# Vision-transformer layer with experts on one core: the lead-in of the projection stage is rearranged

## Chip, cores and metric

The kernel runs on one core of a Trainium2 chip. The metric is device time in microseconds: 1963.33 us, the median of 3 runs (1961.17 to 1964.43). The profiled execution took 1961.83 us, its span in the trace is 1959.8 us.

## The reference

64 images become 64 x 197 tokens of 192 numbers; one attention layer with 8-bit fake quantisation follows, then a mixture of 8 experts. What this case touches lies behind the attention: the quantised output projection, the residual, a layer norm, and the gate that gives each token its two experts.

```python
h = L0_tok(x)                                       # [64, 197, 192]
out = softmax(fq(q) @ fq(k).T * scale) ...          # attention heads
h = h + fq(out) @ fq(w_proj).T + b_proj             # projection and residual
z = layernorm(h)
logits = gelu(z @ w1 + b1) @ w2 + b2                # the gate
topv, topi = top_k(softmax(logits), 2)              # two experts of 8
moe = sum over the two experts of  weight * (gelu(z @ down + db) @ up)
h = h + layer_norm(z + moe, gamma, beta)
```

## The kernel before

The program is a row of blocks of code that all five engines enter together. The last one (`last_stages`, line 2536) holds four stages that run one after the other on every engine: `project`, `plan`, `experts`, `finish`. Before it lie the token embedding, the normalisation, one pass over all scores for their maxima, and the attention itself, which leaves its output, transposed, in two tensors named channels_t.

`project` (line 1591) goes through the 12608 tokens in 24 blocks of 512 and one of 320; `blocks` (line 1536) writes out the first four blocks and the last, and loops over the others four at a time. Each engine has its own function, in which the work of a block stands in `body`, and nothing but semaphores orders them:

- DVE (VectorE) quantises the attention's output of the next block (o_int, lines 1800 to 1805, "oq"), adds projection and residual (line 1894), takes mean and variance (1899, 1905), 1/deviation (1912) and -mean/deviation (1915), and two blocks later ranks the eight logits of each token (`choose`, 1813 to 1850) and makes the row in the expert lists where the token goes (`index`, 1857 to 1862).
- PE (TensorE) has per block eight matmuls of the projection (`output`, 1741 and 1742), eight transposes of the normalised rows (1788, 1789), the gate's first layer (`gate`, 1749 and 1750), its second (`logits`, 1756) and a count by triangular matrices (`count`, 1764 to 1768), from which `index` gets its positions.
- ACT (ScalarE) takes the square root (1705) and the gate's Gelu (1698), which lie in two function tables, normalises the rows into z_rows_a (1716), copies them to z_rows_b (1723), and brings the transposed rows from PSUM (1726, 1727).
- POOL (GpSimd) sends the rows of each block into the expert lists in DRAM: eight indirect DMAs of 128 rows (1687), called scatters below. It waits for `index` of the block.
- SP loads rows of h and, in blocks 1 to 3, the experts' weights.

z_rows_a, z_rows_b and the indices have four buffers, so that ACT may write block n only when the scatters of block n-4 have landed.

In front of block 0 there is a lead-in. POOL sets constants (`start` of `plan`, 1963 to 1966, and 1666 to 1677; semaphore "init" counts eight of them). DVE sets the rows of ones, quantises block 0, and splits the projection's bias, three rows of 192, into three bf16 parts, one in each row (1869 to 1877; "bch" counts its steps, each waits for the one before). PE waits for both counts before its first projection.

`experts` begins with SP, which loads tiles of the lists (line 2122) only when every scatter has landed.

Of the kernel before, what the change touches and what calls it, by code (L numbers as in the profile page):

```python
# [19 lines left out]
F32 = mybir.dt.float32  # L20
BF16 = mybir.dt.bfloat16
# [9 lines left out]
D = 192  # L31
# [1516 lines left out]
def is_block(n, values):  # L1548
    return isinstance(n, int) and n in values
# [41 lines left out]
def project(p, c):  # L1591
# [18 lines left out]
    brow, w1a, w1b, w2, b1, b2 = p.brow, p.w1a, p.w1b, p.w2, p.b1, p.b2  # L1610
    hid = p.sb("gate_hidden", [GATE, BLK], F32, c)
    place = p.sb("sum_places", [128, 2, 4 * (NBLK + 1)], F32, c)
    gt = p.sb("greater", [128, 4, EXP, EXP], F32, c)
    eq = p.sb("equal", [128, 4, EXP, EXP], F32, c)
    lower = p.sb("lower_index", [128, EXP, EXP], F32, c)
    rank = p.sb("rank", [128, 4, EXP], F32, c)
    sel = p.sb("chosen_ab", [128, 2, 4, EXP], F32, c)
    selm = p.sb("chosen_value", [128, 2, 4, EXP], F32, c)
# [5 lines left out]
    idf = p.sb("row_index_f", [128, 8], F32, c)  # L1624
    inside = p.sb("row_is_inside", [128, 1], F32, c)
    upper = p.sb("strict_upper", [128, 128], BF16, c)
    ones = p.sb("ones_b", [128, 128], BF16, c)
    pp = p.ps("proj", [128, 2, 512], F32, c)
    pt = p.ps("z_tp", [128, 2, 512], F32, c)
# [1 line left out]
    pl = [p.ps(f"gate_l{k}", [128, 4, EXP], F32, c) for k in range(2)]  # L1631
    pc = p.ps("counts", [128, 4, EXP], F32, c)
    (init, bch, yo, oq, pj, h2s, sts, ags, rs, rcp, zs, zbs, zt, ztc, gh, hs, lg, ra, chosen, tick_h, added, pre, rb,
     tick_v, tick_p, wts, nms) = p.sems(
        p.ctx, "f", "init bch yo oq pj h2s sts ags rs rcp zs zbs zt ztc gh hs lg ra chosen here added pre rb "
        "tick_v tick_p wts nms")
    h_in = p.sems(p.ctx, "f", "h_in0 h_in1 h_in2 h_in3")
    h2_out = p.sems(p.ctx, "f", "h2_out0 h2_out1 h2_out2 h2_out3")
    sent = p.sems(p.ctx, "f", "sent0 sent1 sent2 sent3")
# [5 lines left out]
    def sync(sp):  # L1645
# [16 lines left out]
            weights(n)  # L1662
        blocks(sp, body, Z)

    def gpsimd(pool):
        pool.memset(p.lg[:], 0.0).then_inc(init, 1)
        pool.memset(p.nmr2[:], 0.0).then_inc(init, 1)
        pool.memset(p.rstd2[:], 0.0).then_inc(init, 1)
        pool.memset(ones[:], 1.0).then_inc(init, 1)
        pool.memset(lower[:], 1.0).then_inc(init, 1)  # L1670
        pool.iota(place[:].rearrange("p a (n t) -> p a n t", t=4), pattern=[[YROWS, 2], [BLK, NBLK + 1], [1, 4]], base=0, channel_multiplier=4,
                  allow_small_or_imprecise_dtypes=True).then_inc(init, 1)
        pool.wait_ge(init, 6)

        pool.affine_select(out=upper[:], in_=ones[:], compare_op=ALU.is_gt, fill=0.0, base=0,
                           pattern=[[1, 128]], channel_multiplier=-1).then_inc(init, 1)
        pool.affine_select(out=lower[:], in_=lower[:], compare_op=ALU.is_gt, fill=0.0, base=0,
                           pattern=[[1, EXP], [-1, EXP]], channel_multiplier=0).then_inc(init, 1)
        pool.wait_ge(init, 8)
        def body(n, s, i, nt):  # L1680


            pool.wait_ge(zbs, n + 1)
            need_apart(pool, rb, RB * (n + 1), tick_p)
            for a, z in enumerate((za, zb)):
                for t, rows in tiles(nt):
                    pool.indirect_dma_start(p.zs[:, :], bass.IndirectOffsetOnAxis(ap=idx[0:rows, s, 4 * a + t:4 * a + t + 1], axis=0),  # L1687
                                            z[0:rows, s, t, :], None).then_inc(sent[s], 16)
        blocks(pool, body, Z)

    def scalar(act):
        act.wait_ge(p.gate_in, 96)
        act.wait_ge(init, 8)

# [35 lines left out]

    def tensor(pe):
        pe.wait_ge(p.gate_in, 96)
        pe.wait_ge(bch, 10)
        pe.wait_ge(init, 8)

        def output(n, s, nt):
            s = s % 2
# [35 lines left out]

        def body(n, s, i, nt):
            first = isinstance(n, int) and n == 0
            if not first:
                gate(n - 1, 128)
            if nt == 128:

                output(n + 1, (s + 1) % Z, 128)  # L1780
            if not first:
# [15 lines left out]
    def vector(dve):  # L1797
# [63 lines left out]
            need(dve, sent[s], 128 * i)  # L1861
            dve.tensor_copy(idx[:, s], idf[:]).then_inc(rb, 1)  # L1862

        link = make_link(dve, bch)
        link(dve.memset(oq1[D1:KB], 1.0))
        quantise(0, 0, BLK)
        dve.wait_ge(p.gate_in, 96)
        rows = slice(D1, KB)
        link(dve.tensor_scalar(brow[rows], brow[rows], p.col(C_ISOUT, D1, KB), None, ALU.mult))
        for j in range(3):  # L1870
            link(dve.tensor_copy(bpart[rows, j], brow[rows]))
            if j < 2:
                link(dve.tensor_tensor(brow[rows], brow[rows], bpart[rows, j], ALU.subtract))
        link(dve.tensor_scalar(bpart[rows, 3], bpart[rows, 0], p.idf[rows, D1:D1 + 1], None, ALU.mult))
        link(dve.scalar_tensor_tensor(out=bpart[rows, 3], in0=bpart[rows, 1], scalar=p.idf[rows, D1 + 1:D1 + 2],
                                      in1=bpart[rows, 3], op0=ALU.mult, op1=ALU.add))
        link(dve.scalar_tensor_tensor(out=p.wp1[rows], in0=bpart[rows, 2], scalar=p.idf[rows, D1 + 2:D1 + 3],
                                      in1=bpart[rows, 3], op0=ALU.mult, op1=ALU.add))
        link(dve.reduce_sum(inside[:], p.idf[:, 0:LASTP], axis=AXL.X))
        link(dve.memset(seen[:], 0.0))  # L1880
        link(dve.memset(za[:, :, :, D:ZW], 0.0))
# [654 lines left out]
def last_stages(p, mid):  # L2536
# [19 lines left out]
    with ExitStack() as c:  # L2556
        finish_sync, finish_gpsimd, finish_tensor, finish_scalar, finish_vector = finish(p, c)
        with nc.Block() as block:  # L2558
# [6 lines left out]

            @block.gpsimd
            def _(pool):
                plan_start(pool)
                project_gpsimd(pool)
                experts_gpsimd(pool)  # L2570
                finish_gpsimd(pool)
# [45 lines left out]
```

## Time and profile before

| | |
|---|---|
| median of 3 runs | 1963.33 us |
| profiled execution / its span | 1961.83 / 1959.8 us |
| attention ends, last block of code begins | about 1204 us |
| first projection on PE | 1210.51 us |
| first scatter / last scatter | 1241.26 / 1505.05 us |
| first load of an expert tile | 1508.21 us |
| busy share of the span | PE 77%, DVE 73%, ACT 70%, POOL 55% |

Times in rows are microseconds from the span's start. In a row of the timeline the start and the duration come first, then engine, line, operation, output<-inputs and shapes; the bracket holds the time that the engine sat idle before it and who ended that. A row with x4 is four instructions merged, with the time from the first's start to the last's end. The busy shares say little here: the stages have different limits, and the stage in question is some 300 us of the whole.

### The profile page before, as it was taken

To read this page: it belongs to the slowest core of one execution; us is meant where nothing else is said; L and a number is where in the kernel's file an instruction comes from. 1 tells how busy PE (TensorE), PEld (TensorE's weight loads), DVE (VectorE), ACT (ScalarE), POOL (GpSimd) and SP (SyncE) were. 2 spreads that over 40 slices of the span, in tenths; PEclk is the share of its full clock that TensorE was granted. 3 is DMA by queue.
4 is the path that set the end of the run, shared out by engine and by line. 5 is a ranking of instruction groups with operands and counts; after the bars stand their busy time and mean duration, and the time that the engine had idled before them with its cause. 6 is when DMAs were issued, how large, how long until landed. Compare 5 with 4: busy or idle time off the path is not lost. (4 is left out here: it accounts for less than half of the span.)

```text
span 1959.8 us, 49622 instructions
## 1 busy us (share of the span) xinstructions
PE 1505.1 (77%) x12363; PEld 1003.9 (51%) x12364; DVE 1424.8 (73%) x3564; ACT 1375.6 (70%) x3779; POOL 1083.4 (55%) x1959
## 2 busy tenths in 40 slices
PE   5999989956565655663688885888881999997686
PEld 5999974411111111111344443555441998887586
DVE  3555567988888888897466666788885777775588
ACT  1333338579999989996799995777661776665685
POOL 2333336645454545552455553577776788887564
PEclk9999988955555555555555555555555999999798
DMA  8564410022222222221644544444433555555695
GB/s 317 230 264 184 169 58 1 1 78 78 78 77 78 77 78 77 81 90 39 145 145 148 150 143 138 140 158 157 154 127 109 135 140 140 142 147 145 227 334 198
DMA packets 128139, 263.30 MB, mean 134 GB/s; under 512 B 28308, under 2 KB 71587, under 8 KB 123496
## 3 DMA queue, kind: packets, MB, share of 16 engines
q1 hardware_dynamic: 99568, 202.16, 32.4%
q0 software_dynamic: 19840, 39.17, 5.6%
q10 hardware_dynamic: 8596, 20.52, 2.9%
q8 instruction: 41, 0.67, 0.1%
q14 instruction: 94, 0.77, 0.1%
HBM read 149.17 MB, written 108.01 MB: 131 GB/s over the span
## 5 line engine op out<-in xcount | busy, mean ns | idle before, releaser
L1071 ACT ACTIVATE exps_summed<-s,neg_shift 128x197 f32<-128x197 f32 x928 | 383.4, 442 | 32.2 <-POOL neg_shift L925 28.9
L1097 DVE TENSOR_REDUCE score_max<-s 128x788 f32 (+3 forms) x320 | 283.7, 889 | 14.8 <-PE s L1009 7.2
L1472 ACT ACTIVATE exps<-st,scalars 128x788 f32<-128x788 f32 (+1 forms) x320 | 246.5, 898 | 16.0 <-PE st L1381 15.9
L2138 POOL DMA_INDIRECT expert_sums<-y_tile,row_places x216 | 219.7, 1017 | 59.5 <-issue 27.9
L401 PE MATMUL mm<-w_tok,x_transposed 128*128 128x192 f32 x1176 | 209.3, 328 | 1.0 <-ACT x_transposed L361 1.0
L1071 ACT ACTIVATION_READ_ACCUMULATOR exps_summed<-s,neg_shift (+1 forms) x928 | 205.5, 221 | 0.0
L361 ACT COPY x_transposed<-tp 128x768 f32<-128x768 f32 x98 | 78.2, 799 | 176.9 <-PE tp L393 176.9
L401 PEld LDWEIGHTS mm<-w_tok,x_transposed 128*128 128x128 f32 x1176 | 190.7, 192 | 1.4 <-ACT x_transposed L361 1.4
L1292 POOL TENSOR_SCALAR probs<-exps 128x788 bf16<-128x788 f32 (+1 forms) x160 | 130.3, 821 | 101.6 <-ACT exps L1472 101.5
L385 POOL TENSOR_SCALAR x_patches<-x_tile 128x768 f32<-128x768 f32 x98 | 81.8, 835 | 188.3 <-PE tp L393 172.5
L1009 PE MATMUL s<-k_int,qk_int 16*128 16x197 bf16 x768 | 98.6, 354 | 103.5 <-ACT exps_summed L1071 86.8
L1292 DVE TENSOR_SCALAR probs<-exps 128x788 bf16<-128x788 f32 (+1 forms) x160 | 94.2, 588 | 106.7 <-ACT exps L1472 73.8
L925 POOL TENSOR_TENSOR neg_shift<-score_max,neg_alpha 128x4 f32<-128x4 f32 (+1 forms) x320 | 64.4, 201 | 184.5 <-DVE score_max L1097 162.3
L2231 ACT ACTIVATE g<-dn,down_bias 128x256 f32<-128x256 f32 x216 | 90.9, 471 | 69.3 <-PE dn L2180 65.5
L1687 POOL DMA_INDIRECT listed_rows<-z_rows_a,row_index x100 | 104.2, 1042 | 63.7 <-DVE row_index L1862 33.5
L1017 PE MATMUL s<-k_int,qk_int 16*64 16x197 bf16 x768 | 59.6, 369 | 96.7 <-ACT exps_summed L1071 96.5
L1082 DVE TENSOR_SCALAR qkv_y<-pqk,scalars 128x394 f32<-128x394 f32 (+1 forms) x192 | 116.5, 607 | 17.8 <-POOL v_slots L913 16.8
L1009 PEld LDWEIGHTS s<-k_int,qk_int 16*128 16x128 bf16 x768 | 26.3, 106 | 190.0 <-ACT exps_summed L1071 134.9
L497 DVE TENSOR_TENSOR h_rows_all<-mm,posb 128x192 f32<-128x192 f32 x98 | 35.0, 358 | 119.8 <-PE mm L401 119.8
L1687 POOL DMA_INDIRECT listed_rows<-z_rows_b,row_index x100 | 99.9, 999 | 30.5 <-issue 27.1
L1381 PE MATMUL st<-q_shifted,k_ones 32*128 32x197 bf16 x768 | 78.8, 347 | 42.3 <-ACT exps L1472 28.9
L2194 PE MATMUL up<-up_hi,g_hi 128*128 x432 | 106.4, 246 | 2.1 <-ACT y_tile L2238 1.6
(418 smaller groups left out, 4631.4 us busy)
## 6 DMA issues: line engine op xcount, KB each, us to landing
x_tile<-in_x SPq DMA_DIRECT2D x21, 1792.0 KB, 11.0
z_tile<-listed_rows SPq DMA_DIRECT2D x108, 196.0 KB
v_ints<-v_slots SPq DMA_DIRECT2D x32, 480.0 KB, 2.5
v_slots_in<-v_ints SPq DMA_DIRECT2D x32, 480.0 KB, 3.7
q_ints<-qk_int SPq DMA_DIRECT2D x32, 295.5 KB, 2.6
k_ints<-k_int SPq DMA_DIRECT2D x32, 295.5 KB, 2.6
q_shifted<-q_ints SPq DMA_DIRECT2D x32, 295.5 KB, 3.7
k_ones<-k_ints SPq DMA_DIRECT2D x32, 295.5 KB, 4.4
```

Of the source, the lines that this page charges most:

```text
L385: pool.tensor_scalar(xs[:, w % 2, :].rearrange("p (f w) -> p f w", w=PATCH), src, 1.0, 0.0, ALU.mult, ALU.add).then_inc(xs_ready, 1)
L401: last = nc.tensor.matmul(mm[t % 2][:, 0:D], xt[:, t % 2, k * ROWS:(k + 1) * ROWS], w_tok[:, k, :], start=(k == 0), stop=(k == KCH - 1))
L1009: ins = nc.tensor.matmul(o[:, 2 * b + m, 0:SEQ], qk[lo:lo + HD, s, g, m * SEQ:m * SEQ + 128], kk[lo:lo + HD, s, g, m * SEQ:(m + 1) * SEQ], ...
L1071: act.activation(gone[:, w % 2, k], ps[(turn + w) % 3][:, k, 0:SEQ], ACT.Exp, scale=alpha, bias=nb[:, s, to:to + 1], accum_out=p.lsum[:, b ...
L1082: dve.tensor_scalar(y[:, f % 2, 0:w], pqk[:, f % 2, 0:w], p.col(C_CQK if f < GRP else C_CV), p.col(C_MQ), ALU.mult, ALU.add).then_inc(y_re ...
L1097: dve.tensor_reduce(columns(m, u), src, op=ALU.max, axis=AXL.X).then_inc(max_done, 1)
L1292: eng.tensor_scalar(pr[:, s, at(u):at(u) + size(u), 0:SEQ], ex[:, v % 4, 0:size(u)], 1.0, 128.0, ALU.mult, ALU.add).then_inc(sem, 1)
L1472: act.activation(ex[:, v % 4, 0:size(u)], src, ACT.Exp, scale=alpha, bias=p.col(C_LNSA)).then_inc(e_ready, 1)
L1687: pool.indirect_dma_start(p.zs[:, :], bass.IndirectOffsetOnAxis(ap=idx[0:rows, s, 4 * a + t:4 * a + t + 1], axis=0), z[0:rows, s, t, :], N ...
L2138: pool.indirect_dma_start(p.yD[:, :], bass.IndirectOffsetOnAxis(ap=to[:, k, t:t + 1].bitcast(U32), axis=0), y[:, k, t, :], None, bounds_ch ...
L2194: last = nc.tensor.matmul(pu[b][:, t, 0:D], v[:, k % G, m, rows], w[:, cols], start=first, stop=(m == 1 and w is p.ul))
L2231: act.activation(g[:, k % 2, m], pd[k % 2][:, m], ACT.Gelu, scale=1.0 / WSCALE, bias=p.db[:, bass.ds(e * 2 + m, 1)]).then_inc(gs, 1)
```

## The change

1. The split of the bias moves from DVE to POOL, as a function that stands ahead of everything else that POOL does in this block of code. In place of three parts and their selection it takes nine instructions on three rows.
2. DVE's lead-in begins with the quantisation; the rows of ones follow behind it. PE waits for nine steps of the bias and for the ones, and for POOL's constants only ahead of its first transposes.
3. ACT takes one square root of a constant ahead of its waits, so that the table of roots is loaded there.
4. In blocks 0 to 2 PE takes the next block's projection ahead of the gate of the block before.
5. The tensors greater, equal and lower_index become bf16.

```diff
-    gt = p.sb("greater", [128, 4, EXP, EXP], F32, c)
-    eq = p.sb("equal", [128, 4, EXP, EXP], F32, c)
-    lower = p.sb("lower_index", [128, EXP, EXP], F32, c)
+    gt = p.sb("greater", [128, 4, EXP, EXP], BF16, c)
+    eq = p.sb("equal", [128, 4, EXP, EXP], BF16, c)
+    lower = p.sb("lower_index", [128, EXP, EXP], BF16, c)
...
+    def bias_rows(pool):
+        rows = slice(D1, KB)
+        over = lambda a: a.broadcast_to([KB - D1, D])
+        link = make_link(pool, bch)
+        link(pool.tensor_tensor(later[rows], p.idf[rows, D1 + 1:D1 + 2], p.idf[rows, D1 + 2:D1 + 3], ALU.add))
+        pool.wait_ge(p.gate_in, 96)
+        link(pool.tensor_tensor(brow[rows], brow[rows], over(p.col(C_ISOUT, D1, KB)), ALU.mult))
+        for j, mask in enumerate((later[rows], p.idf[rows, D1 + 2:D1 + 3])):
+            link(pool.tensor_copy(bpart[rows, j], brow[rows]))
+            link(pool.tensor_tensor(bpart[rows, j], bpart[rows, j], over(mask), ALU.mult))
+            link(pool.tensor_tensor(brow[rows], brow[rows], bpart[rows, j], ALU.subtract))
+        link(pool.tensor_copy(p.wp1[rows], brow[rows]))
...
     def scalar(act):
+        act.activation(root[:], p.col(C_EPS), ACT.Sqrt)
         act.wait_ge(p.gate_in, 96)
         act.wait_ge(init, 8)
...
         pe.wait_ge(p.gate_in, 96)
-        pe.wait_ge(bch, 10)
-        pe.wait_ge(init, 8)
+        pe.wait_ge(bch, 9)
+        pe.wait_ge(ones_in, 1)
...
             first = isinstance(n, int) and n == 0
-            if not first:
+            early = is_block(n, [0, 1, 2])
+            if early:
+                output(n + 1, (s + 1) % Z, 128)
+            if first:
+                pe.wait_ge(init, 8)
+            else:
                 gate(n - 1, 128)
-            if nt == 128:
+            if nt == 128 and not early:
                 output(n + 1, (s + 1) % Z, 128)
...
-        link = make_link(dve, bch)
-        link(dve.memset(oq1[D1:KB], 1.0))
         quantise(0, 0, BLK)
-        dve.wait_ge(p.gate_in, 96)
-        rows = slice(D1, KB)
-        link(dve.tensor_scalar(brow[rows], brow[rows], p.col(C_ISOUT, D1, KB), None, ALU.mult))
-        for j in range(3):
-            link(dve.tensor_copy(bpart[rows, j], brow[rows]))
-            if j < 2:
-                link(dve.tensor_tensor(brow[rows], brow[rows], bpart[rows, j], ALU.subtract))
...
+        dve.memset(oq1[D1:KB], 1.0).then_inc(ones_in, 1)
+        link = make_link(dve, tick_s)
         link(dve.reduce_sum(inside[:], p.idf[:, 0:LASTP], axis=AXL.X))
...
             @block.gpsimd
             def _(pool):
+                p.bias_rows(pool)
                 plan_start(pool)
```

The line `dve.wait_ge(init, 8)` ahead of DVE's block 0, and the same wait on ACT, stay as they were.

PE in the program before, from the end of block 0's transposes (z_tp) to block 1's: gate_h is the gate's first layer of block 0, proj the projection of block 2, gate_l the logits of block 0.

```order
L1788 MATMUL z_tp<-ident_f,z_rows_a 128x128
L1789 MATMUL z_tp<-ident_f,z_rows_a 64x128
L1749 MATMUL gate_h<-z_t,gate_w1a 96x512
L1750 MATMUL gate_h<-z_t,gate_w1b 96x512
L1741 MATMUL proj<-w_proj_q,o_int 128x192
L1742 MATMUL proj<-w_proj_q,o_int 128x192
...
L1756 MATMUL gate_l<-gate_w,gate_hidden 128x8 x4
```

The same place on PE in the changed program (1811 and 1812 are the transposes, 1767 and 1768 the gate, 1759 and 1760 the projection, 1774 the logits):

```order
L1811 MATMUL z_tp<-ident_f,z_rows_a 128x128
L1812 MATMUL z_tp<-ident_f,z_rows_a 64x128
L1759 MATMUL proj<-w_proj_q,o_int 128x192
L1760 MATMUL proj<-w_proj_q,o_int 128x192
...
L1767 MATMUL gate_h<-z_t,gate_w1a 96x512
L1768 MATMUL gate_h<-z_t,gate_w1b 96x512
L1774 MATMUL gate_l<-gate_w,gate_hidden 128x8 x4
```

The projection of block 2 has moved ahead of the gate of block 0, and nothing stands between the gate and the logits any more; the same holds one block later.

POOL at the head of this block of code, in the changed program; the program before begins at the row of tile_number, and its first instructions behind that are the same.

```order
L1671 TENSOR_TENSOR later_rows<-ident_f 3x1
L1673 TENSOR_TENSOR b_proj_rows<-b_proj_rows,scalars 3x192
L1675 CAST b_proj_parts<-b_proj_rows 3x192
L1676 TENSOR_TENSOR b_proj_parts<-b_proj_parts,later_rows 3x192
L1677 TENSOR_TENSOR b_proj_rows<-b_proj_rows,b_proj_parts 3x192
L1675 CAST b_proj_parts<-b_proj_rows 3x192
L1676 TENSOR_TENSOR b_proj_parts<-b_proj_parts,ident_f 3x192
L1677 TENSOR_TENSOR b_proj_rows<-b_proj_rows,b_proj_parts 3x192
L1678 CAST w_proj_q<-b_proj_rows 3x192
L1974 IOTA tile_number 1x108
L1975 MEMSET pad_rows 128x392
```

Nine instructions have come in ahead of the eleven that POOL's "init" count is made of or waits behind.

## Rows read from the trace of the kernel before

**Rows 1.** Timeline, POOL and SP: first, a late and the last scatter, first tile load.

```profile
1241.26 1.23 POOL L1687 DMA_INDIRECT listed_rows<-z_rows_a,row_index  x1 [33.52 <-DVE row_index L1862]
...
1490.11 3.10 POOL L1687 DMA_INDIRECT listed_rows<-z_rows_b,row_index  x1 [0.30 <-issue]
...
1505.05 0.91 POOL L1687 DMA_INDIRECT listed_rows<-z_rows_b,row_index  x1 [0.30 <-issue]
1508.21 20.01 SPq L2122 DMA_DIRECT2D z_tile<-listed_rows  x13
```

**Rows 2.** Waits of POOL: total us, times, longest.

```profile
POOL listed_rows L1687 <- DVE row_index L1862: 36.9, 12, 33.5
```

**Rows 3.** The scatters by their line: duration ns minimum/median/maximum.

```profile
L1687 POOL DMA_INDIRECT listed_rows<-z_rows_a,row_index x100: 907/963/2959, 1241.3 to 1500.2; - x100
```

**Rows 4.** Groups by line and form, the scatters: busy us, mean ns.

```profile
L1687 POOL DMA_INDIRECT listed_rows<-z_rows_a,row_index x100 | 104.2, 1042 | 63.7 <-DVE row_index L1862 33.5 <-issue 30.2
L1687 POOL DMA_INDIRECT listed_rows<-z_rows_b,row_index x100 | 99.9, 999 | 30.5 <-issue 27.1 <-DVE row_index L1862 3.4
```

**Rows 5.** Timeline of the lead-in on POOL, DVE and PE.

```profile
1203.81 0.22 POOL L1963 IOTA tile_number<- 1x108 f32 x1 [9.76 <-POOLq L1295]
...
1205.02 0.51 DVE L1800 TENSOR_SCALAR o_y<-channels_t,scalars 128x512 f32<-128x512 f32 x1
1205.19 0.46 POOL L1667 MEMSET neg_mean_rstd<- 128x100 f32 x1
...
1205.99 0.21 POOL L1669 MEMSET ones_b<- 128x128 bf16 x1
...
1207.37 0.37 POOL L1677 TENSOR_SCALAR_AFFINE_SELECT lower_index<-lower_index 128x64 f32<-128x64 f32 x1
...
1210.51 0.32 PE L1741 MATMUL proj<-w_proj_q,o_int 128*128 128x192 bf16 x1 [8.25 <-DVE w_proj_q L1877]
...
1212.16 1.39 DVE L1894 SCALAR_TENSOR_TENSOR h_rows_out<-proj,scalars,h_rows_in 128x192 f32<-128x192 f32 x4 [0.83 <-PE proj L1742]
```

**Rows 6.** POOL's arithmetic by line and form, in other stages: busy us, mean ns.

```profile
L925 POOL TENSOR_TENSOR neg_shift<-score_max,neg_alpha 128x4 f32<-128x4 f32 x256 | 52.0, 203 | 174.1 <-DVE score_max L1097 151.9 <-ACT exps_summed L1071 11.6 <-issue 9.9
...
L2345 POOL TENSOR_TENSOR y_rows<-h_in,beta 128x768 f32<-128x768 f32 x24 | 43.6, 1817 | 0.1
...
L913 POOL TENSOR_TENSOR v_slots<-v_ends,end_rows 128x192 bf16<-128x192 bf16 x64 | 32.0, 521 | 5.2 <-POOL v_ends L907 4.5
...
L888 POOL TENSOR_SCALAR v_slots<-qkv_y 128x192 bf16<-128x192 f32 x64 | 21.4, 353 | 3.8 <-issue 2.2 <-DVE qkv_y L1082 0.7
```

**Rows 7.** Waits of POOL for its own last instruction.

```profile
POOL v_slots L913 <- POOL v_ends L907: 4.5, 24, 0.2
```

**Rows 8.** Timeline of block 0: the root's table on ACT, and the reciprocal on DVE that needs the root.

```profile
1215.23 1.28 ACT L1705 ACT_TABLE_LOAD   x1 [21.04 <-DVE mv L1905]
...
1216.86 0.18 DVE L1912 RECIPROCAL rstd<-deviation 128x4 f32<-128x4 f32 x1 [0.17 <-ACT deviation L1705]
```

**Rows 9.** Timeline of blocks 1 and 2 on PE, and who it waits for.

```profile
1222.30 2.02 PE L1749 MATMUL gate_h<-z_t,gate_w1a 128*96 128x512 f32 x2 [1.15 <-ACT z_t L1727]
1222.46 0.41 DVE L1805 TENSOR_SCALAR o_int<-o_y 64x512 bf16<-64x512 f32 x1
...
1226.21 0.35 PE L1741 MATMUL proj<-w_proj_q,o_int 128*128 128x192 bf16 x1
...
1226.31 0.68 ACT L1698 ACTIVATE gate_hidden<-gate_h,gate_b 96x512 f32<-96x512 f32 x1 [2.56 <-PE gate_h L1750]
...
1227.47 1.76 PE L1756 MATMUL gate_l<-gate_w,gate_hidden 96*128 96x8 f32 x8
...
1232.18 2.02 PE L1749 MATMUL gate_h<-z_t,gate_w1a 128*96 128x512 f32 x2 [1.15 <-ACT z_t L1727]
...
1238.96 0.19 PE L1764 MATMUL counts<-chosen,strict_upper 128*128 128x32 bf16 x1
```

**Rows 10.** Busy time of the engines in 50 us of the stage, then granted clock.

```profile
1250.00:1300.00 50.00, 43.50 (x156) 24.18 (x155) 43.58 (x169) 35.48 (x62) 38.37 (x39) 0.50 0.47 156
```

More of the change, by code:

```diff
@@ L1626, in project @@
     upper = p.sb("strict_upper", [128, 128], BF16, c)
+    later = p.sb("later_rows", [128, 1], F32, c)
+    root = p.sb("root_table", [128, 1], F32, c)
     ones = p.sb("ones_b", [128, 128], BF16, c)
@@ L1633, in project @@
     (init, bch, yo, oq, pj, h2s, sts, ags, rs, rcp, zs, zbs, zt, ztc, gh, hs, lg, ra, chosen, tick_h, added, pre, rb,
-     tick_v, tick_p, wts, nms) = p.sems(
+     tick_v, tick_p, wts, nms, ones_in, tick_s) = p.sems(
         p.ctx, "f", "init bch yo oq pj h2s sts ags rs rcp zs zbs zt ztc gh hs lg ra chosen here added pre rb "
-        "tick_v tick_p wts nms")
+        "tick_v tick_p wts nms ones_in tick_s")
     h_in = p.sems(p.ctx, "f", "h_in0 h_in1 h_in2 h_in3")
@@ L1663, in sync @@
         blocks(sp, body, Z)
+    def bias_rows(pool):
[10 more added lines that the diff above has]
+        link(pool.tensor_copy(p.wp1[rows], brow[rows]))
+    p.bias_rows = bias_rows
     def gpsimd(pool):
@@ L1862, in index @@
             dve.tensor_copy(idx[:, s], idf[:]).then_inc(rb, 1)
-        link = make_link(dve, bch)
-        link(dve.memset(oq1[D1:KB], 1.0))
         quantise(0, 0, BLK)
-        dve.wait_ge(p.gate_in, 96)
-        rows = slice(D1, KB)
-        link(dve.tensor_scalar(brow[rows], brow[rows], p.col(C_ISOUT, D1, KB), None, ALU.mult))
-        for j in range(3):
-            link(dve.tensor_copy(bpart[rows, j], brow[rows]))
-            if j < 2:
-                link(dve.tensor_tensor(brow[rows], brow[rows], bpart[rows, j], ALU.subtract))
[L1874 to L1878, printed above, removed]
+        dve.memset(oq1[D1:KB], 1.0).then_inc(ones_in, 1)
+        link = make_link(dve, tick_s)
         link(dve.reduce_sum(inside[:], p.idf[:, 0:LASTP], axis=AXL.X))
```

## The prediction

> **What bounds the kernel now.** I read the waits of POOL first, then the timeline from 1200 us to 1530 us, then the line of the scatters. The page's chain that ended last is of no use here, it shows only the last steps of the last stage. Nothing of the change lies outside the projection stage, so the question is what sets the end of that stage. SP's first tile load of the experts stands at 1508.21 us, 2.25 us behind the end of the last scatter (1505.05 + 0.91) [rows 1]. POOL waits for an index 12 times, 36.9 us in all, and 33.5 of these are the wait ahead of the first scatter [rows 2]; so in the other eleven it loses 3.4 us together, about the 0.30 us that it spends between any two scatters [rows 1]. From 1241.26 us to 1505.96 us it therefore sends without a break: 200 scatters, 264.7 us. The median scatter takes 0.963 us [rows 3], the sum of all is 104.2 + 99.9 = 204.1 us [rows 4]. PE, DVE and ACT are busy for 43.5, 43.6 and 35.5 of 50 us [rows 10], but each of them only has to stay ahead of POOL. The stage is the start of the first scatter plus 264.7 us: what the change is worth is how much earlier or later the first index comes, and whether a scatter gets longer or shorter.
>
> **The lead-in.** Before, DVE starts block 0 at 1212.16 us, held by PE, whose first projection waits for the bias until 1210.51 us; 1.65 us lie between [rows 5]. POOL's constants are done at 1207.37 + 0.37 = 1207.74 us and hold nobody. Now POOL does the bias first. It enters the block at 1203.81 us and needs 3.93 us for its constants [rows 5].
>
> Price of the nine new instructions, which the trace doesn't show in this shape. A tensor_tensor of f32 takes 0.203 us for 4 columns and 1.817 us for 768, so 2.11 ns a column and 0.60 us for 192; five of them, 3.0 us (in bf16, 192 columns took 0.521 us). A cast I take as the tensor_scalar of 192 columns, 0.353 us; three, 1.05 us. The sum of two masks on one column is 0.2 us [rows 6]. That is 4.25 us of work. Each step waits for the one before, which cost 4.5 / 24 = 0.19 us where POOL waited for itself [rows 7]; nine, 1.7 us. Together 5.95 us. From below, with bf16's 0.52 and no wait between steps, 3.85 us. From above, 6.95 us: each of DVE's four quantising instructions, which run at this time, holds POOL up by 0.25 us, as one did with the memset of 100 columns that took 0.46 us where one of 128 bf16 columns took 0.21 us [rows 5].
>
> The constants come behind that. Two of them, lines 1667 and 1668, were held up so, and DVE will be done by then: 3.93 - 0.5 = 3.43 us. Init is complete at 1203.81 + 5.95 + 3.43 = 1213.2 us. DVE still waits for all eight of init ahead of block 0, and so does ACT. PE's first projection, free at 1209.8 us, brings nothing. DVE starts block 0 at about 1213.25 us, 1.1 us later than before. Bounds: 3.85 + 3.43 gives 1211.1 us, 1.1 us earlier; 6.95 + 3.93 gives 1214.7 us, 2.5 us later. I take +1.1 us. What stood behind the bias on DVE gains nothing from its removal, since DVE is done with its own lead-in some 1 us behind the ones, near 1208 us, and waits.
>
> The profile speaks against the move in another way too: the 0.51 us of DVE's tensor_scalar at 1205.02 us cover the start of POOL's slow memset [rows 5]. The Trainium skill says why (SBUF — State Buffer, "Who interferes with whom"): a DVE instruction in a two-port mode and a GpSimd instruction shut each other out for the whole instruction. The trace agrees in direction. By that rule alone each of the four could cost POOL its whole length; this is the slow rival below, and its sum is made from rows.
>
> **The root table.** The load of 1.28 us goes from the path of block 0, but DVE's reciprocal, which needs the root, was idle only 0.17 us for it [rows 8]: DVE quantises meanwhile. The transposes of block 0 come 0.17 us sooner, and the copies to z_t with them. The loads of all later blocks stay.
>
> **Projection ahead of the gate.** All times here as if DVE began block 0 when it did before. The gate of block 0 started at 1222.30 us, held by z_t; the projection of block 2 at 1226.21 us, the logits at 1227.47 us [rows 9]. So the gate holds PE for 3.91 us and the projection for 1.26 us. The projection can't start before DVE has quantised block 2, at 1222.46 + 0.41 = 1222.87 us [rows 9]; PE, ready for the gate at 1222.13 us, now waits for it, and the gate starts at 1222.9 + 1.26 = 1224.2 us instead. Gelu began 4.01 us behind the gate's start and takes 0.68 us [rows 9]; with nothing between, the logits come about 4.74 us behind the gate, at 1228.9 us: 1.46 us later than before, and the 0.17 us are lost in it. Before, the projection filled that pause. In block 2 the projection falls into the pause ahead of the gate, 1.15 us in which PE waited for z_t [rows 9]; its 1.26 us fit, as the copies take as long; the gate stays where it is relative to block 1 and the logits come 4.74 us instead of 5.17 us behind it (1227.47 - 1222.30): 0.43 us back. The count of block 0, at 1238.96 us before [rows 9], comes 1.46 - 0.43 = 1.0 us later. DVE gets block 2 some 3 us sooner, but then waits for the root of block 2, which stands on ACT behind the z_t copies of block 1, and these come later. From block 3 on the order is the old one.
>
> **bf16.** Two of the five steps on 256 columns get shorter on DVE (compares read f32, and nothing shows that the reduction changes). At block 0 the count waits for logits on PE, not for the ranking, and later the indices are ahead of POOL; I take nothing. What it may do is to change how DVE's instructions hit the scatters: 204.1 - 200 x 0.963 = 11.5 us of the chain are scatters longer than the median [rows 3, 4], 2.1 us of them the single one at 1490.11 us [rows 1], which fell into the split of the weights on DVE and will so again. Bounds: all but that one gone, -9 us; 25 blocks with one more hit of 0.25 us each, +6 us. I take 0, the rows being silent on the sign.
>
> **Sum.** 1.1 + 1.0 = 2.1 us, bounds of the lead-in -1.1 + 1.0 = -0.1 us and 2.5 + 1.0 = 3.5 us. First scatter at about 1243.4 us, last one done near 1508.1 us, the rest of the kernel moved as a whole. The profiled execution took 1961.83 us, 2.03 us more than its span of 1959.8 us and 1.5 us less than the median of the runs; by the median the forecast is 1963.33 + 2.1 = 1965.4 us. A measurement of this kernel can tell about 0.2%, 3.9 us: that is no change.
>
> **Rivals.**
> - *The lead-in works as the wording has it.* If three-row arithmetic costs only what POOL's smallest costs, 0.2 us a piece [rows 6], the bias takes 1.8 us and init is complete at 1209.05 us; PE is then held by DVE's quantising and ones, some 3.2 us from 1204.05, and DVE starts block 0 at 1209.1 us, 3.1 us sooner. With the reorder's 1.0 us: 1963.33 - 2.1 = 1961.2 us. Against it: POOL's rows grow with columns, not with partitions.
> - *POOL and DVE shut each other out in the lead-in* (slower). Each of four DVE instructions of 0.45 us costs POOL its length, each step waits 0.25 us, the constants keep 3.93 us: 4.25 + 2.25 + 1.8 + 3.93 = 12.2 us, init at 1216.05 us, block 0 3.9 us later, with the reorder 4.9 us: 1968.2 us. It decides from a bias of 7.7 us on, where +3.9 is passed.
> - *The scatters change length by bf16.* With half the long ones gone (4.7 us): 1963.33 + 2.1 - 4.7 = 1960.7 us, and with nearly all gone 1956.4 us; with one hit more per block, 1963.33 + 2.1 + 6.25 = 1971.7 us.
> - *The clock.* PE is granted 0.50, that is 1.2 GHz, all through the stage, although it is busy 87% of the time [rows 10]. If the closer work in blocks 1 and 2 brought 2.4 GHz there, two gates would save some 4 us ahead of the first count: 1963.33 + 2.1 - 4 = 1961.4 us; if it lasted, POOL would bound the rest all the same. Block 1 had gate, projection, logits and transposes with no break before and rose to nothing.
>
> **How the numbers follow.** The forecast has 0.55, the lead-in that works 0.14, the lock 0.12, shorter scatters 0.10, longer ones 0.05, the clock 0.04. Faster by over 0.2%, below 1959.4 us, is found only in the far half of the shorter scatters and at the edge of the first rival and the clock: 0.12. Slower, above 1967.3 us: the lock, longer scatters, and a little of the forecast's upper edge: 0.17. The rest, 0.71, is no change. The range, 1959.5 to 1969.0 us, takes in the bounds of the lead-in, a run's own spread of some 1.5 us, the first two rivals and the near half of the third.
>
> **What would show it.** Right: POOL's nine instructions take about 6 us, DVE's first addition of the residual starts at 1213 us and is released by POOL, PE's first projection starts before 1210 us and doesn't matter; no table load at block 0's root; in block 1 PE idles ahead of the projection of block 2 and again ahead of the logits; the first scatter starts at 1242 to 1245 us and the scatters run without a break to the end. Wrong: the first scatter earlier than 1240.5 us; an index that POOL waits for in the middle of the stage; a mean scatter off by over 0.02 us from 1.02 us, which is 4 us in 200; or a first tile load that no longer follows the last scatter by 2.25 us.

## The result and the profile after

| | before | changed |
|---|---|---|
| median | 1962.49 us (17 runs) | 1959.81 us (17 runs) |
| profiled execution / span | 1961.83 / 1959.8 us | 1957.71 / 1955.9 us |
| POOL enters the last block of code | 1203.81 us | 1200.96 us |
| DVE begins block 0, from POOL's entry | 8.35 us | 7.89 us |
| first scatter, from DVE's block 0 | 29.10 us | 28.26 us |
| last scatter ends, from POOL's entry | 302.15 us | 301.31 us |

The ratio is 0.9985, 95% interval 0.9978 to 0.9992: 2.7 us faster, where 2.1 us slower was forecast. All that follows is counted from the moment POOL enters the last block of code. That moment is 2.85 us earlier in the second profile, in code that the change doesn't touch; in 14 profiles of this case it lies anywhere between 1200.96 and 1205.65 us. Read from the span's start, each row of after would look 2.85 us too good.

Timeline of the lead-in of the changed kernel, answering to [rows 5] (start, duration, engine, line, operation, in the bracket the idle time and who ended it):

```profile
1200.96 0.19 POOL L1671 TENSOR_TENSOR later_rows<-ident_f 3x1 f32<-3x1 f32 x1 [9.78 <-POOLq L1295]
...
1201.22 0.60 POOL L1673 TENSOR_TENSOR b_proj_rows<-b_proj_rows,scalars 3x192 f32<-3x192 f32 x1
1201.38 0.72 DVE L1824 TENSOR_SCALAR o_y<-channels_t,scalars 64x512 f32<-64x512 f32 x1
...
1204.69 0.54 POOL L1677 TENSOR_TENSOR b_proj_rows<-b_proj_rows,b_proj_parts 3x192 f32<-3x192 f32 x1
1205.29 0.34 POOL L1678 CAST w_proj_q<-b_proj_rows 3x192 bf16<-3x192 f32 x1
...
1205.73 0.32 PE L1759 MATMUL proj<-w_proj_q,o_int 128*128 128x192 bf16 x1 [6.34 <-POOL w_proj_q L1678]
...
1208.46 0.29 POOL L1694 TENSOR_SCALAR_AFFINE_SELECT lower_index<-lower_index 128x64 bf16<-128x64 bf16 x1
1208.85 1.39 DVE L1905 SCALAR_TENSOR_TENSOR h_rows_out<-proj,scalars,h_rows_in 128x192 f32<-128x192 f32 x4 [3.53 <-POOL lower_index L1694]
```

POOL's last constant releases DVE, as forecast, and PE's first projection, 3 us ahead of that, matters to nobody. But the bias took 4.67 us, not 5.95 us, and the constants 3.05 us, not 3.43 us. The timeline of blocks 1 and 2 on PE, in which PE takes the gates of blocks 0 and 1, answering to [rows 9]:

```profile
1219.63 0.35 PE L1759 MATMUL proj<-w_proj_q,o_int 128*128 128x192 bf16 x1 [1.99 <-DVE o_int L1828]
...
1220.89 1.92 PE L1767 MATMUL gate_h<-z_t,gate_w1a 128*96 128x512 f32 x2
1222.73 1.37 PE L1768 MATMUL gate_h<-z_t,gate_w1b 64*96 64x512 f32 x2
1224.14 0.68 ACT L1716 ACTIVATE gate_hidden<-gate_h,gate_b 96x512 f32<-96x512 f32 x1 [3.90 <-PE gate_h L1768]
1224.88 1.06 PE L1774 MATMUL gate_l<-gate_w,gate_hidden 96*128 96x8 f32 x8 [0.77 <-ACT gate_hidden L1716]
...
1229.69 1.30 PE L1767 MATMUL gate_h<-z_t,gate_w1a 128*96 128x512 f32 x2
1230.93 1.09 PE L1768 MATMUL gate_h<-z_t,gate_w1b 64*96 64x512 f32 x2
...
1233.30 1.67 PE L1774 MATMUL gate_l<-gate_w,gate_hidden 96*128 96x8 f32 x8 [1.27 <-ACT gate_hidden L1716]
1234.82 0.19 PE L1782 MATMUL counts<-chosen,strict_upper 128*128 128x32 bf16 x1
```

Both pauses of the forecast are there, 1.99 us ahead of the projection and 0.77 us ahead of the logits. What is new is the length of the gate: its second half takes 1.37 us in block 1 and 1.09 us in block 2, its first half 1.30 us in block 2, where 2.02 us stood in [rows 9]. PE by stretches of 2 us (length, busy time, granted clock, DMA share, GB/s) says why: the clock rises from 0.50 to 1.00, from 1.2 to 2.4 GHz, twice ahead of the first count. Before, it was 0.50 there throughout.

```profile
1220.00:1222.00 2.00, 2.00 (x9) 0.50 1.09 333
1222.00:1224.00 2.00, 2.00 (x3) 0.67 1.10 325
1224.00:1226.00 2.00, 1.16 (x9) 1.00 1.14 218
1226.00:1228.00 2.00, 1.37 (x7) 0.68 0.41 105
1228.00:1230.00 2.00, 2.00 (x12) 0.50 0.35 135
1230.00:1232.00 2.00, 2.00 (x4) 0.96 0.00 0
```

From the first scatter on nothing is new. POOL's wait for an index, answering to [rows 2], and the busy times in 50 us, answering to [rows 10]:

```profile
POOL listed_rows L1704 <- DVE row_index L1885: 31.7, 12, 28.4
```

```profile
1250.00:1300.00 50.00, 43.90 (x165) 25.49 (x165) 42.81 (x171) 37.32 (x66) 38.12 (x40) 0.50 0.46 157
```

Of POOL's 31.7 us 28.4 us are ahead of the first scatter; the chain of 200 lasts 265.16 us (264.7 us before).

### The profile page after: what moved, and what is told of

It reads as the page before. It is cut to its first block and busy times, and to the rows that moved or that the text cites. A ratio compares the mean times of both kernels' runs of the same rounds, so it can differ in the third digit from the quotient of the medians.

```text
span 1955.9 us, 49625 instructions
## 1 busy us (share of the span) xinstructions
PE 1501.6 (77%) x12363; PEld 1001.2 (51%) x12364; DVE 1413.7 (72%) x3555; ACT 1374.8 (70%) x3780; POOL 1084.0 (55%) x1968
## 5 line engine op out<-in xcount | busy, mean ns | idle before, releaser
L1472 ACT ACTIVATE exps<-st,scalars 128x788 f32<-128x788 f32 (+1 forms) x320 | 246.3, 894 | 16.1 <-PE st L1381 16.0
L1704 POOL DMA_INDIRECT listed_rows<-z_rows_a,row_index x100 | 104.2, 1042 | 58.5 <-issue 29.9
L1704 POOL DMA_INDIRECT listed_rows<-z_rows_b,row_index x100 | 100.3, 1003 | 30.5 <-issue 27.4
```

The source lines that it names most:

```text
L1472: act.activation(ex[:, v % 4, 0:size(u)], src, ACT.Exp, scale=alpha, bias=p.col(C_LNSA)).then_inc(e_ready, 1)
```

## Experiments

All runs in one table; the three times in us are read from each kernel's one profile, the first and the last of them from POOL's entry. "Stretches" says in which blocks the granted clock was seen at 1.00 ahead of the first count; block 1 holds the gate of block 0, block 2 that of block 1.

| kernel | DVE block 0 | first scatter behind it | last scatter ends | stretches | ratio to before (95%) |
|---|---|---|---|---|---|
| before | 8.35 | 29.10 | 302.15 | none | |
| changed | 7.89 | 28.26 | 301.31 | 1, 2 | 0.9985 (0.9978 to 0.9992) |
| e1 old order | 7.90 | 28.90 | 301.61 | none | 0.9995 (0.9986 to 1.0004) |
| e2 new order alone | 8.34 | 28.96 | 302.14 | 2 | 0.9996 (0.9987 to 1.0005) |
| e3 lead-in alone | 7.89 | 29.18 | 302.28 | none | 1.0000 (0.9991 to 1.0009) |
| e4 three constants | 6.53 | 28.61 | 299.83 | 2 | 0.9989 (0.9980 to 0.9997) |
| e5 changed, again | 7.90 | 28.35 | 301.08 | 1, 2 | 0.9991 (0.9982 to 1.0000) |
| e6 block 1 only | 7.90 | 30.62 | 303.28 | none | 0.9999 (0.9990 to 1.0008) |
| e7 block 2 only | 6.53 | 28.60 | 300.34 | 2 | 0.9989 (0.9980 to 0.9998) |
| e8 ranking ahead | 6.52 | 23.81 | 344.09 | 2 | 1.0200 (1.0186 to 1.0213) |
| e9 old order, filled | 6.51 | 23.59 | 294.36 | 0, 1, 2 | 0.9950 (0.9938 to 0.9963) |
| e10 new order, filled | 6.52 | 25.99 | 296.04 | 0, 1, 2 | 0.9974 (0.9964 to 0.9984) |
| e11 filled at the start | 6.53 | 23.67 | 295.10 | 1, 2 | 0.9956 (0.9944 to 0.9969) |
| e12 filled more | 6.53 | 23.58 | 293.90 | 0, 1, 2 | 0.9962 (0.9949 to 0.9975) |

The medians of e1, e2, e3 and e6 can't be told from that of before. What these runs show is read from one profile each; the two profiles of the changed kernel ("changed" and e5) lie 0.09 us apart at the first scatter.

**e1.** The changed kernel, reorder undone:

```diff
-            early = is_block(n, [0, 1, 2])
+            early = is_block(n, [0])
```

> The changed kernel with the projection of blocks 1 and 2 back behind the gate; lead-in, root table and bf16 stay changed. Numbers are counted from the moment POOL enters the last block of code. Theory (the closer work in blocks 1 and 2 brings TensorE a higher granted clock, and that pays for the reorder): with the old order the granted clock stays at 0.50 from block 0 to the first count; DVE begins block 0 at +7.9 us, the first scatter comes 28.9 us later (29.10 before, less 0.17 for the root), at +36.8 us, 0.65 us later than in the changed kernel; the time lies about 0.6 us below the kernel before. Rival (the reorder costs the 1.0 us of the forecast and another part pays): the clock is above 0.50 here too, and the first scatter comes at +35.2 us, 1 us earlier than in the changed kernel, the time 2 us below the kernel before. Second rival (the gain lies ahead of this stage, a difference from run to run): the time is as far below the kernel before as the changed one's, and the times from POOL's entry say nothing of it.

The first scatter came 28.90 us behind DVE's block 0 at a clock of 0.50, the theory's number. So the reorder as it ran is worth 0.64 us. The first rival falls.

**e2.** The kernel before with `early = is_block(n, [0, 1, 2])` and nothing else.

> The kernel before with the new order of blocks 1 and 2 alone. Theory (clock): TensorE is granted more than 0.50 in stretches between the gate of block 0 and the first count; DVE begins block 0 at +8.35 us as before, the first scatter comes 28.4 us later instead of 29.10, at +36.8 us; time 0.7 us below the kernel before. Rival (the clock stays at 0.50, the working of the forecast holds): the logits of block 0 come 1.46 us later, the first scatter at 29.10 + 1.0 = 30.1 us behind DVE's block 0, at +38.5 us; time 1.0 us above the kernel before.

Half of each. In block 1 the clock stayed at 0.50, and the logits of block 0 came 16.67 us behind DVE's block 0 instead of 15.31: 1.36 us later, the forecast's 1.46. In block 2 it rose, and the logits came 3.60 us behind the gate, not the 4.74 us of the forecast:

```profile
1225.64 1.92 PE L1749 MATMUL gate_h<-z_t,gate_w1a 128*96 128x512 f32 x2
1227.48 2.02 PE L1750 MATMUL gate_h<-z_t,gate_w1b 64*96 64x512 f32 x2
...
1235.15 1.31 PE L1749 MATMUL gate_h<-z_t,gate_w1a 128*96 128x512 f32 x2
1236.39 1.10 PE L1750 MATMUL gate_h<-z_t,gate_w1b 64*96 64x512 f32 x2
```

At 0.50 the working held; the clock gave back 1.14 us, and the order alone came out even.

**e3.** The lead-in alone: old order, no root ahead, f32 comparisons.

> The kernel before with the lead-in alone changed (bias rows on POOL, the ones behind the quantisation, TensorE's waits); old order, no root ahead, comparisons in f32. Theory: POOL needs 4.7 us for the bias rows and 3.05 us for its constants, DVE begins block 0 at +7.9 us, held by the last constant; then 29.1 us as before with the clock at 0.50; first scatter at +37.0 us, time 0.45 us below the kernel before, which these runs can hardly tell. Rival (it is the lead-in that brings the higher clock, by TensorE's earlier start): the granted clock is above 0.50 in blocks 1 and 2 with the old order too, and the first scatter comes at +35.5 us or earlier, time 2 us below.

7.89 us and 29.18 us at 0.50: 0.46 us for the lead-in, and it doesn't bring the clock.

**e4.** The changed kernel with

```diff
-        dve.wait_ge(init, 8)
+        dve.wait_ge(init, 3)
...
+            if is_block(n, [2]):
+                dve.wait_ge(init, 8)
```

the second ahead of the first ranking.

> The changed kernel, with DVE waiting ahead of block 0 for the first three of POOL's constants only, and for all eight ahead of its first ranking. Theory (the last constant is what holds DVE there, 1.4 us behind the projection): DVE begins block 0 at +6.5 us, held by TensorE's first projection; ACT's own wait for the constants ends before its first root is due; the first scatter comes 28.3 us later, at +34.8 us, and the time falls by 1.4 us against the changed kernel, some 4 us below the kernel before. Rival (the higher clock depends on how the work happens to fall, and with DVE earlier it does not come): DVE begins at +6.5 us, the clock stays at 0.50, the first scatter comes 29.9 us later, at +36.4 us, no gain over the changed kernel. Second rival (the scatter chain is not bound by its first index): the first scatter comes earlier, and POOL waits for the index of block 1 or 2 instead; no gain.

DVE began 1.36 us sooner; its releaser is now POOL's third constant, 0.1 us behind the projection:

```profile
1212.18 1.39 DVE L1905 SCALAR_TENSOR_TENSOR h_rows_out<-proj,scalars,h_rows_in 128x192 f32<-128x192 f32 x4 [2.16 <-POOL rstd L1685]
```

The clock rose in block 2 only, so 28.61 instead of 28.26 us; 1.0 us of the 1.36 us reached the first scatter.

**e5.** The changed kernel, unaltered.

> The changed kernel once more, unaltered. What is open: its gain by the runs is 2.7 us, while from POOL's entry into the last block of code to the last scatter the two profiles differ by 0.84 us only. Theory (the rest is the time ahead of the stage, which differs from run to run, and chance in the medians): POOL enters anywhere between 1200.9 and 1205.7 us, as in the six profiles so far; the first scatter comes 28.2 to 29.0 us behind DVE's block 0, as the higher granted clock falls into block 1, block 2 or both; the time lies 1 to 2.5 us below the kernel before. Rival (the two profiles show the whole, and the change also shortens something ahead of the stage): POOL enters at 1201 us again, and the time lies 2.7 us or more below.

POOL entered at 1203.69 us, so the early entry of the first profile was chance. The clock rose in both blocks again, the first scatter came 28.35 us behind DVE's block 0, and the time was 1.5 us below before (0 to 3.5 us). The rival falls.

**e6.** `early = is_block(n, [0, 1])` in the changed kernel.

> The changed kernel with the projection ahead of the gate in block 1 only, block 2 in the old order. It asks for the first half of the reorder alone. Theory (the working of the forecast is right at 1.2 GHz, and the clock comes on top): at 0.50 the logits of block 0 come 1.5 us later than in the old order, 16.6 us behind DVE's block 0, and the first scatter 30.2 us behind it, 1.3 us later than the old order's 28.90; each stretch at 1.00 takes up to 1.1 us off, so 29.1 us at the least. Time 0.5 to 1 us above the old order with the same lead-in, that is at about the kernel before. Rival (the reorder in block 1 is what pays, by the clock): first scatter 28.3 us behind DVE's block 0 or earlier.

30.62 us, 1.72 us later than the old order, and no stretch at 1.00. Up to the transposes of block 1 PE does here what it does in the changed kernel, yet the gate of block 0 stayed at 2.02 us:

```profile
1224.15 1.91 PE L1767 MATMUL gate_h<-z_t,gate_w1a 128*96 128x512 f32 x2
1225.99 2.02 PE L1768 MATMUL gate_h<-z_t,gate_w1b 64*96 64x512 f32 x2
```

Six profiles have this order in block 1 and no fillers (changed, e2, e4, e5, e6, e8): the clock rose there in two. Six have the new order in block 2 (e7 for e6): it rose there in all. Four have the old order in block 2 and no fillers (before, e1, e3, e6): in none. The Trainium skill (TensorE: Matmul & The Clock Gate, "What's actually happening") says that the rise isn't tied to the kernel's own start and so falls differently in each run; block 1 agrees.

**e7.** e4 with `early = is_block(n, [0, 2])`.

> The kernel in which DVE waits for three constants only, with the projection ahead of the gate in block 2 only, block 1 in the old order. It asks for the second half of the reorder alone, and whether it is the better version. Theory: DVE begins block 0 at +6.5 us from POOL's entry; logits of block 0 15.1 us behind that; in block 2 the projection fits in the pause ahead of the gate, the logits come 4.74 us behind the gate at 0.50 and 3.6 us at 1.00, so the first scatter 28.5 us behind DVE's block 0 without a higher clock and 27.3 us with one, at +35.0 or +33.9 us; time 2.5 to 3.5 us below the kernel before. Rival (it is the reorder of block 1 that brings the clock): 0.50 throughout and 28.5 us.

Neither. The clock rose in block 2, but the projection of block 3 had to wait 1.36 us for DVE's quantisation, the gate came at 21.30 us instead of 19.82 us, and most of what the clock gave went there; 0.3 us of gain over e1 is left at the first scatter:

```profile
1231.25 0.35 PE L1759 MATMUL proj<-w_proj_q,o_int 128*128 128x192 bf16 x1 [1.36 <-DVE o_int L1828]
```

The pause of block 2 that the forecast took as free was here a wait for DVE. That this is so because block 1 came sooner is likely, but not shown.

**e8.** e4 with DVE's `choose` and `index` of block n-2 ahead of the wait for the root, and PE's `count` ahead of the gate.

> The kernel in which DVE waits for three constants only, with DVE's ranking and index of block n-2 ahead of its wait for the root of block n, and TensorE's count of block n-2 ahead of the gate, in all blocks. DVE stands 5.5 us in block 2 for the root of block 2 while the logits of block 0 have been there since 17.1 us behind its block 0. Theory (the path to the first index is then logits, ranking, count, index): the first scatter comes 23 us behind DVE's block 0, 5 us sooner; the indices of the next blocks follow every 10.1 us, as before, against 10.4 us that POOL needs, so most of it lasts to the end of the stage: time 5 to 6 us below the kernel before. Rival (the root of block n, and with it the normalised rows, comes later by the ranking, and the stage is then bound by DVE and ACT): POOL waits for an index in several blocks, and the time is at or above that of the kernel with three constants.

The first scatter came 23.81 us behind DVE's block 0, as the theory had it, and the kernel was 2% slower: ratio 1.0200 (1.0186 to 1.0213). The rival was right on POOL, wrong on the engine; it is PE that stands, with the gate behind the count:

```profile
PE counts L1782 <- DVE chosen L1850: 84.3, 22, 4.4
```

An order good for one block was a loss in the 22 others, and POOL waited for 24 indices, 81.2 us, 22.5 us of it ahead of the first scatter.

**e9, e10.** If the clock pays and not the order, it should pay with the old order too. e4, with matmuls that nobody reads where PE stands idle:

```diff
+        def fill(k):
+            wide = ones[:].rearrange("p (o c) -> p o c", o=1).broadcast_to([128, 4, 128])
+            for _ in range(k):
+                nc.tensor.matmul(pg[:].rearrange("p (a c) -> p a c", a=4), ones[:], wide, start=True, stop=True)
...
+            if first:
+                pe.wait_ge(init, 8)
+                fill(6)
...
             if first:
-                pe.wait_ge(init, 8)
+                fill(2)
...
+            if nt == 128:
+                fill(2)
```

The first six stand in block 0 ahead of the projection of block 1, two behind it, and two behind the transposes of each block of 512. e9 has `early = is_block(n, [0])`, e10 has `[0, 1, 2]`.

> Old order of blocks 1 and 2, DVE waiting for three constants, and TensorE given matmuls whose result nobody reads (128x128 by 512 columns, bf16) where it would stand idle: 6 ahead of the projection of block 1, 2 behind it, 2 behind the transposes of every block. It takes the clock away from the order. Theory (the clock is what pays, whatever brings it): the granted clock rises above 0.50 around the gates of blocks 0 and 1 with the old order too; at 1.00 the gate takes 1.95 us instead of 3.9 us, and each of the two gates on the path then brings the first scatter forward by up to 2 us: 25 to 27 us behind DVE's block 0 instead of 28.9 us; if the clock stays up through the later blocks their indices follow, and the time falls 2 to 4 us below the kernel with three constants. Rival (this kind of work does not raise the clock): 0.50 all through, first scatter 28.9 us behind DVE's block 0, as two matmuls of 0.43 us fit in the pause of 1.15 us; time as the kernel with three constants or up to 0.5 us above it. Second rival (the fillers hold the gate up more than the clock gives): first scatter later than 29.5 us.

> The same fillers in the kernel with three constants and the new order of blocks 1 and 2. Theory: without a higher clock in block 1 the new order costs there, so this one gains only if the fillers bring the clock into block 1 in each run: logits of block 0 at 16.0 us behind DVE's block 0 or earlier instead of 16.67 us, first scatter 27.5 us or less instead of 28.61 us; time 1 us below the kernel with three constants. Rival (no effect on the clock): 28.6 us and the time of the kernel with three constants.

PE in e9 at the gate of block 0, and then the clock by stretches:

```profile
1218.57 0.85 PE L1795 MATMUL gate_h<-ones_b 128*128 128x512 bf16 x2
1219.92 1.10 PE L1767 MATMUL gate_h<-z_t,gate_w1a 128*96 128x512 f32 x2 [0.51 <-ACT z_t L1745]
1220.95 1.09 PE L1768 MATMUL gate_h<-z_t,gate_w1b 64*96 64x512 f32 x2
...
1222.83 1.06 PE L1774 MATMUL gate_l<-gate_w,gate_hidden 96*128 96x8 f32 x8
```

```profile
1218.00:1222.00 4.00, 3.49 (x11) 0.87 1.06 312
1222.00:1226.00 4.00, 3.31 (x27) 1.00 1.17 279
1226.00:1230.00 4.00, 3.03 (x13) 1.00 0.63 206
```

The old order, with the gate at 1.10 + 1.09 us, has its first scatter at 23.59 us, 5.3 us ahead of e1 (whose DVE waits for all eight constants; the old order with three and no fillers was not run), and the kernel is 0.5% faster. That is more than the theory's 25 to 27 us; transposes (0.27 for 0.42 us), projection and logits got shorter as well. With fillers in both, the new order is 2.40 us later than the old (25.99 against 23.59). From 9.3 us behind DVE's block 0 up to the logits of block 0 both stand at 1.00, and there the new order is 1.51 us later (14.30 against 12.79 us): by itself it costs. The rest can't be put down to the order alone, since e10 stood at 0.50 from 16.1 to 19.5 us and e9 did not.

**e11, e12.** e9 with the fillers behind the transposes in blocks 0 to 2 only; e9 with `fill(8)` and `fill(3)`.

> The old order with three constants and the fillers of TensorE in blocks 0 to 2 only, none in the later blocks. It asks whether the stage is its first index plus POOL's unbroken sends, as the forecast had it. Theory (it is): the first scatter comes 23.6 us behind DVE's block 0, as with fillers in all blocks; from block 3 on the granted clock is back at 0.50 and the indices follow every 10.1 us, still faster than POOL's 10.4 us, so no wait of POOL returns, the last scatter ends 264 to 265 us behind the first, and the time is that of the kernel with fillers in all blocks within 1 us, some 10 us below the kernel before. Rival (the higher clock in the later blocks is needed too): POOL waits for indices in the first ten blocks, and the last scatter ends 267 us or more behind the first; time 3 us or more above the kernel with fillers in all blocks.

> The old order with three constants and more fillers: 8 ahead of the projection of block 1, 2 behind it, 3 behind the transposes of every block. Theory (what matters is that the clock is up at the gates of blocks 0 and 1, and it is already): the first scatter within 0.7 us of the 23.6 us behind DVE's block 0, earlier where the clock now rises before the first transposes; time within 1.5 us of the kernel with 6, 2 and 2. Rival (three fillers of 0.43 us hold the gate up where the clock is at 0.50, as the pause is 1.15 us): the first scatter later than 24.3 us, time 1 us or more above.

e11 is the forecast's own model, tested: from 1250 us on its clock is 0.50, and still POOL has an index in hand all the time.

```profile
1250.00:1300.00 50.00, 43.91 (x164) 24.81 (x163) 42.83 (x172) 36.08 (x65) 38.23 (x39) 0.50 0.46 153
```

The chain lasts 264.9 us and ends 0.74 us behind e9's; the medians, 1953.24 and 1951.24 us, stand 2.0 us apart with intervals that overlap. In e12 the logits of block 0 come 0.9 us sooner and the first scatter at the same time: the clock fell back to 0.50 behind these logits, the transposes of block 1 took 0.42 us, in e9 0.27 us, and the logits of block 1 come at 20.38 us in both. The median of e12, 1955.68 us, is 4.4 us above e9's, where at most 1.5 us was expected, but the intervals overlap and its last scatter ends 0.46 us sooner than e9's, so this stage doesn't explain it. e9 and e11 beat both kernels; of the two, e11 with fewer fillers is the one to keep.

## Why the prediction was wrong

Two terms of the sum came out with the other sign, in about equal parts. The first scatter was forecast 2.1 us later and came 1.30 us sooner, 3.40 us off: the reorder is 1.64 us of that, the lead-in 1.56 us, root table and bf16 0.2 us (0.28 less the 0.08 us below). Counted as the forecast counts, the first scatter stood at 1203.81 + 36.15 = 1239.96 us, ahead of the 1240.5 us that it had named as a sign of being wrong. The median of 1959.81 us lies in its range all the same, at the lower edge; that is luck, no step of the sum led there. It also took 0.2% as what can be told; with 17 runs each the interval was 0.07% to either side.

**What bounds the stage** was right. First scatter plus an unbroken chain held in every kernel but e8 (a chain of 263.5 to 265.2 us where the forecast had 264.7), and the first tile load still follows the last scatter by 2.24 us.

**Projection ahead of the gate** is the step whose mechanism failed. It was put at +1.0 us; e1 against the changed kernel shows -0.64 us. Its mechanism at 1.2 GHz was right: PE waits for block 2's quantisation, the logits of block 0 come 1.36 us (e2) to 1.56 us (e6) later, forecast 1.46. What was wrong is that PE's clock was taken as given. The prediction had the clock as a rival, with 0.04, on the argument that block 1 of before, with 8.7 us of unbroken work (1222.30 to 1231.03 us), rose to nothing. That argument says what one order of work did not do, not what another will: the new order sets other matmuls side by side. In block 2, where the projection now stands between transposes and gate, the clock rose each time; in block 1 it rose in two of six profiles, and what decides there is open. The rival's price, 4 us for two gates, was too high as well: the clock rose only in the second half of block 1's gate. From gate to logits the changed kernel took 3.99 us in block 1, for 4.63 us at 0.50 (e2), and 3.61 us in block 2, for the forecast's 4.74 us. That is 1.77 us back, against the order's own 1.0 us.

**Lead-in**: right in mechanism, wrong in size: +1.1 us forecast, -0.46 us measured (e3). The work on POOL was as priced, 4.10 us against 4.25 us. The term that was off is the wait between steps: 0.07 us a step (4.67 - 4.10 over eight), not the 0.19 us of [rows 7], 0.6 us in all for the 1.7 us of the sum. The second is the constants, 3.05 us against 3.43 us. The two memsets of 100 columns took 0.18 us each, with DVE done, for 0.46 and 0.45 us before, and that was allowed for. What was not is that the later ones got shorter too: the memset of `lower_index` 0.15 us, now in bf16, for 0.43 us, the iota of 200 columns 0.56 us for 0.74 us, the two selects 0.29 us for 0.35 and 0.37 us.

The slow rival had POOL pay for DVE's quantising. It paid little: its tensor_tensor took 0.56 to 0.61 us beside it and 0.50 to 0.54 us behind it. DVE paid: `o_y` and `o_int` of 64 partitions took 0.72 us each, 0.47 and 0.41 us when DVE quantised block 1. Before, beside POOL's constants, only the second was long:

```profile
1205.45 0.47 DVE L1801 TENSOR_SCALAR o_y<-channels_t,scalars 64x512 f32<-64x512 f32 x1
1205.96 0.51 DVE L1804 TENSOR_SCALAR o_int<-o_y 128x512 bf16<-128x512 f32 x1
1206.40 0.86 DVE L1805 TENSOR_SCALAR o_int<-o_y 64x512 bf16<-64x512 f32 x1
```

The Trainium skill (SBUF — State Buffer, "Who interferes with whom") says that of a DVE instruction in a two-port mode and a GpSimd instruction the one that issues first has the shared ports for its whole length, and the other waits. The trace agrees in part: the two rows of 0.72 us began 0.16 and 0.13 us behind a tensor_tensor of POOL, but `o_int` of 128 partitions, 0.25 us behind a cast of POOL, took 0.45 us, for 0.43 us in block 1.

**Root table**: forecast 0.17 us, measured 0.28 us together with bf16 (e3 against e1).

**bf16**: zero, as forecast. Two of the five steps shortened (0.43 to 0.29 us), and the scatters' sum went from 204.1 to 104.2 + 100.3 = 204.5 us, as [rows 4] has it in the changed kernel:

```profile
L1704 POOL DMA_INDIRECT listed_rows<-z_rows_a,row_index x100 | 104.2, 1042 | 58.5 <-issue 29.9 <-DVE row_index L1885 28.7
L1704 POOL DMA_INDIRECT listed_rows<-z_rows_b,row_index x100 | 100.3, 1003 | 30.5 <-issue 27.4 <-DVE row_index L1885 3.0
```

**The sum.** To the first scatter: lead-in -0.46, root and bf16 -0.28, reorder -0.64, less 0.08 us by which e3's path from DVE's block 0 to the first scatter was longer than that of before: 1.30 us, as 37.45 - 36.15 us has it. The chain took 0.46 us of that back. The two profiles of the changed kernel show 0.84 and 1.07 us at the last scatter, the runs 2.7 us (1.6 to 4.3) and 1.5 us. What the rest of the 2.7 us is, no run settles; POOL's entry differs by up to 4.7 us from run to run, and e5's smaller gain fits chance; that is not shown. Open too is what makes the clock rise in block 1 in one run and not in the next.

## What to carry to other kernels

An engine's clock is an input that an order of work can change: where a stretch on the critical path stands at 0.50, price each reorder at both levels, and test the clock by itself with work that nobody reads. Compare profiles from an event inside the stage, not from the span's start. Where one engine drains an unbroken queue, only what stands ahead of its first item pays, and even an order that brings the first item 4.8 us sooner (e8 against e4) loses if it slows the period behind it.

## What the runs showed of the hardware

- With fillers of bf16 in PE's idle time the granted clock went from 0.50 to 1.00 behind block 0's transposes, near 1219 us in e9, and the gate from 2.02 + 2.02 us to 1.10 + 1.09 us, the logits of a block from 1.76 to 1.06 us. The busy time of a stretch doesn't tell its clock: in e9 PE was busy 3.03 of the 4 us from 1226 us on, at 1.00; before, 4.00 of the 4 us from 1224 us on, at 0.50.

```profile
1224.00:1228.00 4.00, 4.00 (x14) 0.50 1.15 288
```

- POOL's arithmetic on three rows of 192 columns costs about what it costs on 128 rows: 0.50 to 0.61 us a tensor_tensor (0.521 us for 128x192 in bf16, [rows 6]), 0.34 to 0.42 us a cast (0.353 us for a tensor_scalar of 128x192), with 0.07 us between dependent steps.
